# A selective-scan block on eight cores: four exchanged states a step, and ScalarE's work in another order

### What is the reference?

```python
dt = softplus(einsum('bkrl,kcr->bkcl', dt, dt_proj_w) + dt_proj_b)   # k: 2 directions, c: 256 channels
A = -exp(A_log)
def step(hs, inp):                       # over 4096 tokens
    x_t, dt_t, B_t, C_t = inp
    dA = exp(dt_t[..., None] * A[None])  # 16 states: the decays
    hs = hs * dA + (dt_t * x_t)[..., None] * B_t[:, :, None, :]
    y_t = einsum('bkcn,bkn->bkc', hs, C_t)
    return hs, y_t
y = ys[:, 0] + ys[:, 1, :, ::-1] + ...   # both directions, and the skip Ds * x
y = layernorm(y) * silu(z)
y = layernorm(out_proj(y))
return fc2(y) + x
```

### What does the change do?

The exchanged states are chosen by the kind of step. A two-unit step has states 2, 8 and 11, and every other step has four: 4, 6, 8 and 11 in the first direction, and 4, 6, 8 and 10 in the second. Beside each state stands the state behind whose product with C GpSimd makes its u, which can lie in the step before. On ScalarE, the SBUF decays of the state two behind an exchanged one are made one turn earlier than they were, in front of the PSUM decays, and so are the table visit for SiLU at state 0, the copy of the low ranks and the linear part of dt. The copies of the out-projection come behind them. The variance's added constant and the negated mean move to ScalarE, from VectorE and GpSimd, and the moments of the first norm, its inverse root and its scaling move to other turns.

```diff
-SWAPPED = (4, 7, 10)
+EXCHANGED_EARLY = ((2, 15), (8, 4), (11, 8))
+EXCHANGED = ((4, 0), (6, 3), (8, 5), (11, 8))
+EXCHANGED_POST = ((4, 0), (6, 3), (8, 5), (10, 7))
...
+def exchanged(s):
+
+    if UNITS[s][0] is not None:
+        return EXCHANGED_EARLY
+    return EXCHANGED_POST if s // WINS % DIRS else EXCHANGED
+
+
+def is_swapped(s, n):
+
+    return any(n == state for state, _ in exchanged(s))
+
+
+def made_ahead(s, n):
+
+    return 3 <= n < STATES and is_swapped(s, n - 2) and not is_swapped(s, n)
+
+
+def made_after(s, n):
+
+    here = [(s, state) for state, slot in exchanged(s) if slot == n and slot < state]
+    if s + 1 < IMAGES * STEPS:
+        here += [(s + 1, state) for state, slot in exchanged(s + 1) if slot == n and slot > state]
+    return here
...
+
+            def moments_out(i, p):
+
+                act.wait_ge(s_mom[i], BLOCKS * (p + 1))
+                wait(act, s_shift[i], p)
+                run(var_eps[i][:, :], moments[i][:, :, 1], ACT.Identity, bias=eps[:, 0:1]).then_inc(s_ve[i], 1)
+                run(negated[i][:, :], moments[i][:, :, 0], ACT.Copy, scale=-1.0).then_inc(s_neg[i], 1)
 
...
-            decays(0, 0)
-            decays(0, 1)
+            for n in (0, 1):
+                if not is_swapped(0, n):
+                    decays(0, n)
...
@@ -1040,25 +1078,34 @@
                 for n in range(STATES):
 
                     if n + 2 < STATES:
-                        if n + 2 not in SWAPPED:
+                        if not is_swapped(s, n + 2) and not made_ahead(s, n + 2):
                             decays(s, n + 2)
-                    elif not st.last:
+                    elif not st.last and not is_swapped(s + 1, n + 2 - STATES):
                         decays(s + 1, n + 2 - STATES)
                     if n % 2 == 1:
                         keep_carry(st, n)
-                    if n + 1 in SWAPPED:
-                        swapped_decays(s, n + 1)
                     if n % 2 == 0:
                         m = n // 2 + 2
                         if m < STATES // 2:
                             load_bc(s, par, m)
                         elif not st.last:
                             load_bc(s + 1, nxt, m - STATES // 2)
-
                     if n == 0 and st.finish is not None:
                         nc.scalar.preload_act_table_set(SILU_SET)
                         silu_xi_z(st.finish)
                         nc.scalar.preload_act_table_set(LN_EXP_SET)
+                    if n == 1 and not st.last:
+                        copy_low(s + 1, nxt)
+                    if n in (3, 4) and not st.last:
+                        dt_linear(s + 1, n - 3)
+                    if made_ahead(s, n + 3):
+                        decays(s, n + 3)
+                    if is_swapped(s, n + 1):
+                        swapped_decays(s, n + 1)
+                    if n == 3 and st.post2:
+                        copy_o(st.p2, 0)
+                    if n == 5 and st.post2:
+                        copy_o(st.p2, 1)
                     if st.early is not None:
                         if n == 5:
                             nc.scalar.preload_act_table_set(SILU_SET)
...
-
                     if n == 2 and st.keep_y0:
                         act.wait_ge(s_y, s * STATES)
                         wait(act, s_yt, st.b * WINS)
                         nc.scalar.copy(y0[:, blocks_of(st.keep_window), :], y_bank[:, :, :]).then_inc(s_y0, 1)
-
                     if n == 2 and st.post1:
                         total_y(s, st.p1)
-                    if n in (3, 5) and st.post2:
-                        copy_o(st.p2, (n - 3) // 2)
-                    if not st.last:
-                        if n == 1:
-                            copy_low(s + 1, nxt)
-                        if n == 3:
-                            dt_linear(s + 1, 0)
-                        if n == 4:
-                            dt_linear(s + 1, 1)
-                        if n == 5:
-                            dt_softplus(s + 1)
-                        if n == 15:
-                            for a in (1, 0):
-                                fill_dtx(s + 1, a)
-
+                    if n == 5 and not st.last:
+                        dt_softplus(s + 1)
+                    if n == 15 and not st.last:
+                        for a in (1, 0):
+                            fill_dtx(s + 1, a)
...
                     if st.post2:
+                        if n == 8:
+                            moments_out(1, st.p2)
                         if n == 9:
                             normalize(1, o, st.p2)
+                        if n in (10, 11):
+                            copy_ot(st.p2, n - 10)
+                    if st.post1:
                         if n == 10:
-                            copy_ot(st.p2, 0)
-                        if n == 11:
-                            copy_ot(st.p2, 1)
-                    if st.post1 and n == 8:
-                        normalize(0, yt, st.p1)
-
-                    if st.late is not None and n == (12 if st.early is None else 13):
+                            moments_out(0, st.p1)
+                        if n == 12:
+                            normalize(0, yt, st.p1)
+                    if st.late is not None and n == (11 if st.early is None else 13):
                         nc.scalar.preload_act_table_set(SILU_SET)
                         silu_hidden(st.late, pre_bank if st.early is None else post_bank)
                         nc.scalar.preload_act_table_set(LN_EXP_SET)
...
@@ -1182,17 +1221,10 @@
             def norm_moments(i, p):
 
                 dve.wait_ge(s_stat[i], BLOCKS * (p + 1))
-                wait(dve, s_shift[i], p)
-                V.memset(var_eps[i][:, :], EPS).then_inc(s_ve[i], 1)
+                wait(dve, s_neg[i], p)
                 for j in range(BLOCKS):
                     V.bn_aggr(moments[i][:, j, :], stats[i][:, j, :]).then_inc(s_mom[i], 1)
 
-            def norm_var(i, p):
-
-                dve.wait_ge(s_ve[i], 2 * p + 1)
-                dve.wait_ge(s_mom[i], BLOCKS * (p + 1))
-                V.tensor_tensor(var_eps[i][:, :], var_eps[i][:, :], moments[i][:, :, 1], ALU.add).then_inc(s_ve[i], 1)
-
...
-                    if n in SWAPPED:
+                    if is_swapped(s, n):
                         rows = rows[::-1]
                     V.tensor_tensor_scan(h[:, n % RING, a, way], rows[0], rows[1],
...
                     if st.post1:
-                        if n == 5:
+                        if n == 4:
+                            dve.wait_ge(s_yt, st.p1 + 1)
+                            norm_stats(0, yt, st.p1)
                             norm_moments(0, st.p1)
...
-                    if st.post1:
-                        if n == 4:
-                            dve.wait_ge(s_yt, st.p1 + 1)
-                            norm_stats(0, yt, st.p1)
-                        if n == 5:
-                            norm_var(0, st.p1)
-                    if st.post2:
-                        if n == 7:
-                            norm_var(1, st.p2)
...
             def inverse_root(i, p):
 
-                pool.wait_ge(s_ve[i], 2 * p + 2)
+                pool.wait_ge(s_ve[i], p + 1)
+                wait(pool, s_norm[i], p)
                 G.tensor_tensor(rstd[i][:, :], var_eps[i][:, :], minus_half[:, :], ALU.pow).then_inc(s_rstd[i], 1)
-                wait(pool, s_norm[i], p)
+                pool.wait_ge(s_neg[i], p + 1)
                 pool.wait_ge(s_rstd[i], p + 1)
-                G.tensor_tensor(var_eps[i][:, :], moments[i][:, :, 0], minus_one[:, :], ALU.mult).then_inc(s_neg[i], 1)
-                pool.wait_ge(s_neg[i], p + 1)
-                G.tensor_tensor(shift[i][:, :], var_eps[i][:, :], rstd[i][:, :], ALU.mult).then_inc(s_shift[i], 1)
+                G.tensor_tensor(shift[i][:, :], negated[i][:, :], rstd[i][:, :], ALU.mult).then_inc(s_shift[i], 1)
...
-            def make_u(st, n):
-
-                pool.wait_ge(s_bc[n // 2 % C_PAIRS], 16 * (2 * st.s + n // C_RING + 1))
+            def make_u(s, n):
+
+                pool.wait_ge(s_bc[n // 2 % C_PAIRS], 16 * (2 * s + n // C_RING + 1))
+                pool.wait_ge(s_dtx, HALVES * (s + 1))
                 G.tensor_tensor(decay[:, n % RING, :, :], dtx[:, :, :],
                                 bc_rows[:, n % C_RING, 0, :].rearrange("p (a n) -> p a n", a=1).broadcast_to((P, HALVES, WIN)),
                                 ALU.mult).then_inc(s_su, 1)
...
+            for n, slot in exchanged(0):
+                if slot > n:
+                    make_u(0, n)
...
-                    if n + 3 in SWAPPED:
-                        make_u(st, n + 3)
-                    if st.post1 and n == 5:
-                        inverse_root(0, st.p1)
+                    for s1, n1 in made_after(st.s, n):
+                        make_u(s1, n1)
                     if st.post2 and n == 7:
                         inverse_root(1, st.p2)
+                    if st.post1 and n == 10:
```

(16 more changed lines are left out.)

### Where does the old version spend its time?

How to read it: one execution, slowest core, us unless ns; L and a number is a source line. 1 busy time by engine, 2 the same in 40 slices (tenths; PEclk the granted TensorE clock), 3 DMA queues, 4 the chain that set the end, 5 groups by cost and what they waited for, 6 DMA issues and landing times.

```text
span 1967.8 us, 22693 instructions; the slowest of 8 cores (1952.4 to 1967.8 us)
## 1 busy us (share of the span) xinstructions
PE 1470.5 (75%) x7012; PEld 1113.8 (57%) x7012; DVE 1764.2 (90%) x2192; ACT 1269.3 (65%) x2117; POOL 1657.6 (84%) x868
## 2 busy tenths in 40 slices
PE   6889888897777778878798877765566666766665
PEld 5566666675555556655577655554344444544553
DVE  1089999889999999999999999999999999999991
ACT  1377777776667777677677666665555666656652
POOL 0188898888989998988999888999998989998982
PEclk9877787787888888888777777786766677877776
DMA  3455556555554545455565565544445445544430
GB/s 84 137 168 177 162 188 206 180 177 191 184 189 174 174 170 183 166 189 173 174 199 174 172 208 178 178 170 174 178 168 182 175 152 179 184 164 168 171 129 32
DMA packets 116957, 333.56 MB, mean 170 GB/s; under 512 B 48134, under 2 KB 65872, under 8 KB 84068
## 3 DMA queue, kind: packets, MB, share of 16 engines
q10 hardware_dynamic: 38912, 270.55, 39.0%
q1 hardware_dynamic: 77924, 61.56, 11.6%
HBM read 309.01 MB, written 23.07 MB: 169 GB/s over the span
## 4 chain that ended last, share of the span: by engine, by line
DVE 25%; PE 21%; issue 20%; POOL 18%; ACT 10%; DMA 4%; ACTq 1%; SPq 1%; DVEq 0%; POOLq 0%
DVE h L1210 18%; POOL hc L1335 14%; DVE u_bank L1203 7%; PE y_bank L514 4%; PE post_bank L524 3%; PE pre_bank L556 2%; PE u_bank L524 2%; PE post_bank L609 2%; PE pre_bank L546 2%; DMA dt_b<-in_dt_b 2%; POOL decay L1316 2%; ACT decay L931 1%; ACT u_bank L951 1%; ACT o L992 1%; POOL dt L1304 1%
## 5 line engine op out<-in xcount | busy, mean ns | idle before, releaser
L1335 POOL TENSOR_TENSOR hc<-h,bc_rows 128x1024 f32<-128x1024 f32 x512 | 1203.8, 2361 | 155.4 <-DVE h L1210 147.2
L1210 DVE TENSOR_TENSOR_SCAN h<-decay,carry,u_bank 128x512 f32<-128x512 f32 x728 | 888.6, 1262 | 6.8 <-ACT carry L945 6.6
L514 PE MATMUL y_bank<-ident,hc 128*128 128x128 f32 x4096 | 662.4, 319 | 195.5 <-POOL hc L1335 175.6
L514 PEld LDWEIGHTS y_bank<-ident,hc 128*128 128x128 f32 x4096 | 571.8, 165 | 359.7 <-POOL hc L1335 243.8
L931 ACT ACTIVATE decay<-dt,A 128x512 f32<-128x512 f32 x832 | 550.4, 713 | 70.3 <-DVE h L1210 67.4
L1203 DVE TENSOR_TENSOR u_bank<-dtx_bank,bc_rows 128x512 f32<-128x512 f32 x832 | 529.4, 682 | 58.9 <-ACT dtx_bank L905 57.9
L951 ACT ACTIVATE u_bank<-dt,A 128x512 f32<-128x512 f32 x192 | 130.3, 686 | 225.8 <-DVE h L1210 225.7
L1210 DVE TENSOR_TENSOR_SCAN h<-u_bank,carry,decay 128x512 f32<-128x512 f32 x168 | 205.0, 1261 | 50.0 <-issue 44.0
L1316 POOL TENSOR_TENSOR decay<-dtx,bc_rows 128x1024 f32<-128x1024 f32 x96 | 226.7, 2362 | 22.7 <-DMA bc_rows<-bc_scratch 22.7
L556 PE MATMUL pre_bank<-low_rows,dt_w 16*128 16x512 f32 x128 | 97.5, 851 | 99.0 <-ACT dt_lin L914 98.3
L546 PE MATMUL pre_bank<-xi,low_w 128*48 128x512 f32 x128 | 101.4, 939 | 90.4 <-ACT xi_out L858 50.1
(11 more groups left out here) (122 smaller groups left out, 1538.5 us busy)
## 6 DMA issues: line engine op xcount, KB each, us to landing
bc_rows<-bc_scratch ACTq DMA_DIRECT2D x256, 1024.0 KB, 5.2
xi<-xi_scratch SPq DMA_DIRECT2D x32, 512.0 KB, 5.6
xi_scratch<-xi_out SPq DMA_DIRECT2D x32, 256.0 KB, 3.3
z_scratch<-z_out SPq DMA_DIRECT2D x32, 256.0 KB, 4.3
z_in<-z_scratch SPq DMA_DIRECT2D x16, 512.0 KB, 5.1
x_in<-in_x SPq DMA_DIRECT2D x16, 256.0 KB, 5.7
out<-result SPq DMA_DIRECT2D x16, 256.0 KB, 2.7
x_halo<-in_x SPq DMA_DIRECT2D x28, 128.0 KB, 7.8
```

The source lines that it names most:

```text
L514: return mm(out, in_, ident[:, :], is_transpose=True, start=start, stop=True, skip_group_check=True)
L1210: V.tensor_tensor_scan(h[:, n % RING, a, way], rows[0], rows[1], 0.0 if st.fresh else carry[:, n, a:a + 1], ALU.mult, ALU.add).then_inc(do ...
L1335: G.tensor_tensor(hc[:, n % RING, :, :], h[:, n % RING, :, :], bc_rows[:, n % C_RING, 1, :].rearrange("p (a n) -> p a n", a=1).broadcast_t ...
```

### How long did it take before?

| | |
|---|---|
| time, median of 3 (lowest, highest) | 1965.13 us (1963.56, 1981.42) |
| profiled execution: its time, span of its slowest core | 1969.61 us, 1967.8 us |
| VectorE busy (DVE) | 1764.2 us, 90% of the span |
| GpSimd busy (POOL) | 1657.6 us, 84% |
| TensorE busy (PE), granted clock of the core | 1470.5 us, 75%, 0.785 |
| ScalarE busy (ACT) | 1269.3 us, 65% |
| a scan of 128x512; a product u of 128x512 on VectorE | mean 1262 ns; mean 682 ns |
| GpSimd: h times C, x512; u of an exchanged state, x96 | mean 2361 ns; mean 2362 ns |
| GpSimd: negation of the means, x32 | 6.5 us in all |
| VectorE: memset and add of the variance, x32 each | 2.0 us and 12.1 us in all |
| VectorE waiting for the first step | 57.9 us once, beside ScalarE's fill of dt x |

### What was predicted before the run?

VectorE was taken to set the pace in the steps, with GpSimd taking over in steps with both norms. 1965 - 31 - 6 - 25 + 25 = 1928 us, 8 times in 10 between 1898 and 1957.

### What happened to the run time?

New time over old: 0.9651, so faster.

The changed kernel takes 1898.23 us (median of 4, 1896.81 to 1899.98), and the ratio to the kernel before is 0.9651 (95% interval 0.9589 to 0.9712). The two profiled executions took 1969.61 and 1899.2 us, with spans of 1967.8 and 1897.4 us.

The account below looks back on a forecast made before the run.

Parts of the forecast that it names:

- The added exchanges, 31 us: In 26 of the 32 steps, one exchange more saves VectorE 1.18 us each, 31 us in all.
- The recovered waits, 25 us: VectorE's waits at the scans: earlier decays, dt and table visits on ScalarE remove about 25 of 67 us, mostly in two-unit steps.
- The new waits, 25 us: Charge of 25 us for VectorE waiting on GpSimd's products in steps with both norms and on PSUM decays due more often.
- GpSimd would become the limit in the steps with norms: In steps with both norms, added products bring GpSimd from 95.6 to 99 us busy per 100, so VectorE waits for it.
- The operations taken off VectorE, 6 us: Variance add and memset leave VectorE: 14.1 us of records, 6 counted because some long ones overlap a wait.
- The way to the other side: At added exchanges, waits of 2 us or more eat 62 us and 20 more: about 1985 us; slower by over 1%, 0.10.

### Why the kernel gained 66 us and not 37

The kernel went from 1964.4 to 1898.2 us (medians of four). The prediction was 1928 us, as the sum of four terms: 31 us for the added exchanges, 6 us for the small operations taken off VectorE, 25 us of waits recovered, and 25 us of new waits charged against them. The direction was right, and so was the work. The two terms of waits were to cancel, and came out at a gain of 30.3 us: VectorE's idle time in the steps fell from 67.3 to 37.0 us. The table sorts this idle time by the state before whose scans it stands (us, means over the eight cores; the 16 states of all 32 steps, those with little left out). The last row is the changed kernel with ScalarE's old order put back.

| state | 0 | 2 | 4 | 6 | 7 | 8 | 10 and 11 | 14 | all |
|---|---|---|---|---|---|---|---|---|---|
| before | 0.5 | 0.1 | 6.8 | 0.1 | 49.4 | 0.0 | 3.9 | 6.4 | 67.3 |
| after | 1.1 | 3.6 | 5.5 | 1.7 | 0.5 | 2.2 | 6.9 | 15.6 | 37.0 |
| after, old order | 2.8 | 0.0 | 1.4 | 36.2 | 0.5 | 1.8 | 2.1 | 20.6 | 65.5 |

**The added exchanges, 31 us, and VectorE's work.** An exchanged state, for which GpSimd makes the product u and ScalarE the decays in PSUM, so that VectorE only scans, costs VectorE 2.35 us and a plain one 3.53, before and after. In the steps VectorE's busy time fell by 38.1 us against the 37 that the first two terms forecast. As a tally of work this was right.

**The recovered waits, 25 us. This is the step that failed.** The term was half of what came, and its cause was another one. Before the change 49.4 of the 67.3 us stood before the scans of state 7, 27.9 of them in the two-unit steps (the first six, in which two units of the next windows are worked on beside the scan) and 21.5 in the others. The changed kernel exchanges state 7 nowhere, and 0.5 us are left there: 48.9 us recovered. The prediction put the recovery down to ScalarE's new order. But with the old order put back and the new states kept, state 7 has 0.5 us too, and the two-unit steps lost none of their gain. With the old exchanged states 4, 7 and 10 put back in the two-unit steps in place of 2, 8 and 11, and the new order kept, the kernel took 1922.4 us and these steps had 27.2 us of idle time again, in place of 4.1; in its trace the PSUM decays of state 7 come behind a visit to another function table and the softplus, and VectorE waits 2.92 us for them. So which states are exchanged is what counts. That the 24.3 us which the two-unit steps gave lie near the 25 of the prediction is luck. The new order does something else: it keeps waits from arising at the new exchanged state 6, 1.7 us in place of 36.2. With the old order the kernel took 1926.6 us, and the plain steps lost all that the fourth exchange had given them.

**The new waits, 25 us.** At all states but 7 the idle time rose from 17.9 to 36.5 us, by 18.6 us, so new waits came, and the charge for them was 6 us too high. A wait that falls away at one state can return at a later one of the same step, so part of the 18.6 us may be of that kind; in no group of steps is the idle time more than 1 us above that of before. The largest part was not foreseen: 9.2 us more before state 14, which is plain. Waits that GpSimd's product for an exchanged state ended last rose from 3.9 to 8.9 us only. The prediction read rightly that GpSimd would become the limit in the steps with norms: in the last six steps, 26 to 31, with norms and no unit beside them, it is busy 335.1 of 337.0 us. But GpSimd's share, 95.6 us of 100 and 99 with the added product, was that of one stretch, at the old length of the step; the six steps together had 320.9 of 350.4 us, 92%. Per step it had 53.5 us of work before, one product of 2.36 us more and two negations of 0.2 us less makes 55.5 us, and the step took 350.4 / 6 = 58.4 us. The new limit thus bounds the gain of such a step at about 2.9 us and left room for most of it: the step gained 13.4 / 6 = 2.2 us. With one exchanged state less, these steps took 0.35 us longer each and not 1.18, since VectorE was then the limit again at almost the same length.

**The operations taken off VectorE, 6 us.** As work this term was near: the memsets and adds had 14.1 us of records, some of it overlapping a wait. As a part of the change it was far too small. With these operations and their turns put back, the kernel took 1946.4 us, 48 us more. An add of 128x4 elements on VectorE waits while GpSimd runs one product after the other: of 32 adds the longest took 1.28 us before the change and 5.59 us here, and their sum rose from 12.1 to 57.4 us. The exchanged states bring this about: put alone into the kernel before, they raised the sum from 12.1 to 65.3 us. So in those steps the fourth exchange was worth nothing with the add left where it was. Taking the add to ScalarE is one way out; another turn on VectorE was not tried, though most of the wait, 47.8 of 57.0 us as means over the cores, stands at the turn of the first norm.

**The main cause.** Most of VectorE's waits stood before one exchanged state, state 7 (49.4 of 67.3 us), and the change no longer exchanges it; beside that, a fourth exchange and the operations moved to ScalarE took 38.1 us of work off VectorE. In the two-unit steps the new states give 24 us and need nothing else. In the other steps they need the two other parts: ScalarE's PSUM decays in time (28 us at stake) and, in those with norms, no add of VectorE that waits for GpSimd (48 us at stake). The new exchanged states put alone into the kernel before took 1955.7 us, ratio 0.9931: they gave 24.8 us in the two-unit steps and nothing in the plain ones, and cost 13.5 us in steps 26 to 31. With three exchanged states in place of four and all else as changed, the kernel took 1930.8 us. The fourth exchange is thus worth 1.06 us in a plain step and 0.35 us in steps 26 to 31, which with three are already 11.3 of their 13.4 us shorter than before. Putting back one part at a time costs 24, 33, 28 and 48 us, 133 us for a gain of 66, so these prices must not be added up.

The way to the other side that the prediction named, GpSimd's products and ScalarE's exponentials late at each added exchange, did not come about, but the run with the exchanged states alone shows part of it: there the plain steps were idle for 12.0 us in place of 2.0, nearly all of it before state 6.

What stays open: why taking one exchanged state out lengthened the waits of steps 10 to 15, with norms and a unit, by 8.7 us (6.4 of them before state 4); whether the add could have stayed on VectorE at another turn; and by what rule the add gets in between two products of GpSimd. Before the change an add that had to wait came through at the end of the product that it met, mostly after 0.8 us and after 1.28 us at the longest. With the fourth exchange some still do, after 1.1 us, and others wait until GpSimd stops.

### What carries over to other kernels?

A second engine's busy share, read at the old length of a stage, says at what length it takes over as the limit; that bounds the gain, and is not a charge on it. Before an engine is filled up, look for small operations of its neighbour that have to get in between its instructions: here an add of 0.13 us became one of 5.4 us. Sort the waits by the point of the loop at which they stand before explaining them: here 49.4 of 67.3 us stood at one state of sixteen. When work is exchanged between engines at certain points of a loop, choose the points by what the third engine does just before them; in the two-unit steps that was worth 24 us for the same work.

### What did the runs show of the hardware?

VectorE's add of 128x4 elements with its operands in SBUF took 0.13 us while GpSimd was idle and up to 6.3 us while GpSimd ran products of 2.36 us one behind the other; the same holds for a form with one SBUF tensor and a constant (0.14 us, and up to 5.6 us on the profiled core). VectorE's statistics of 128x256 elements, which also read one SBUF tensor, took 0.41 us each in every kernel, and the means of its products and scans, which have an operand in PSUM, stayed within about 10 ns.

The Trainium skill, page "SBUF — State Buffer", section "SBUF: two separate sides", says that VectorE and GpSimd share a pair of ports as an exclusive lock, held for a whole instruction, and that VectorE needs it in a 2-port mode or with two SBUF inputs, then only against a GpSimd operation that reads SBUF. The trace agrees that such an add is held off by GpSimd's products, which read SBUF: 5.43 us in place of 0.13. Read as a lock that is free again at the end of the instruction that the add meets, it fits the kernel before (0.8 us, at the end of one product) but not the 5.43 us, which outlasted the ends of two products of 2.36 us; the measurement decides.

The same skill, page "VectorE: DVE Perf Modes", section "Mode 2×_2P — use both read ports for one tensor", says that a scalar operation on one SBUF tensor can use both read ports. That would fit the waiting of the one-input add; no run here shows which mode it ran in.
